# Building the mask bias on ScalarE with Relu, the scores scaled by 2^-90 through the query weights

**Profiler page.** The page is one execution under the profiler, slowest core; times in us unless marked ns, Lnnn a source line. Parts: engine busy times, 40 slices in busy tenths (PEclk is TensorE's granted clock), DMA queues, the critical chain, the costliest instruction groups (busy, mean ns, idle before and its releaser), DMA issues. The chain is left out here.

```text
span 1657.8 us, 28491 instructions
## 1 busy us (share of the span) xinstructions
PE 1624.9 (98%) x8164; PEld 1360.0 (82%) x8164; DVE 1099.7 (66%) x2483; ACT 732.6 (44%) x1439; POOL 586.5 (35%) x510
## 2 busy tenths in 40 slices
PE   8999999999999999999999999999999999999997
PEld 6888888888888888888878888888888888888876
DVE  5555454554566656665576787887887777887775
ACT  5554444454444444444324344344344344344343
POOL 0000000000000000000037677677777777777773
PEclk9999999999999999999999999999999999999999
DMA  7655555555556665666856666656666656666651
GB/s 291 221 198 188 186 191 179 189 202 189 206 188 222 206 212 179 219 219 212 297 205 198 206 197 198 211 191 198 206 196 200 213 190 199 211 191 199 205 183 53
DMA packets 195520, 333.33 MB, mean 201 GB/s; under 512 B 21520, under 2 KB 117264, under 8 KB 194576
## 3 DMA queue, kind: packets, MB, share of 16 engines
q1 hardware_dynamic: 188704, 317.02, 58.0%
q10 hardware_dynamic: 6768, 15.73, 2.5%
HBM read 272.11 MB, written 60.56 MB: 201 GB/s over the span
## 5 line engine op out<-in xcount | busy, mean ns | idle before, releaser
L436 DVE TENSOR_TENSOR adj_parts<-adj_raw,adj_parts 128x512 fp32r<-128x512 f32 x512 | 349.7, 691 | 315.4 <-ACT adj_parts L297 314.7
L297 ACT ACTIVATE adj_parts<-adj_raw 128x512 fp32r<-128x512 f32 x512 | 320.7, 631 | 392.8 <-PE aggP L574 389.5
L968 POOL TENSOR_TENSOR pm<-pm,adj 128x512 f32<-128x512 f32 x252 | 336.7, 1349 | 89.5 <-ACT pm L1054 80.1
L285 POOL TENSOR_TENSOR rstd<-veps,neg_half 128x1 f32<-128x1 f32 x32 | 18.0, 562 | 816.4 <-DVE veps L524 816.4
L973 POOL TENSOR_TENSOR flip_parts<-flip_raw,flip_parts 128x512 fp32r<-128x512 f32 x155 | 206.7, 1333 | 133.0 <-ACT flip_parts L1060 131.3
L1153 DVE CUSTOM_DVE_ANT_0 pm<-scoreP,bias 128x512 f32<-128x512 f32 x256 | 175.9, 687 | 100.3 <-PE scoreP L1261 92.2
L1054 ACT ACTIVATE pm<-pm,nmax 128x512 f32<-128x512 f32 x256 | 182.3, 713 | 110.5 <-DVE nmax L1162 110.5
L1276 PE MATMUL accP<-node_x,flip_parts 128*128 128x512 f32 x620 | 230.6, 406 | 0.0
L572 PE MATMUL aggP<-adj_parts,node_x 128*128 128x512 f32 x512 | 201.4, 393 | 7.7 <-DVE adj_parts L436 7.7
L1259 PE MATMUL scoreP<-node_h,q 128*128 128x512 f32 x512 | 204.5, 399 | 1.7 <-PEq L69 1.7
L572 PE MATMUL aggP<-adj_parts,node_h 128*128 128x512 f32 x512 | 202.2, 395 | 0.0
(11 more groups left out here) (180 smaller groups left out, 2654.3 us busy)
## 6 DMA issues: line engine op xcount, KB each, us to landing
adj_raw<-adjT SPq DMA_DIRECT2D x256, 512.0 KB, 3.4
adj<-adjN SPq DMA_DIRECT2D x128, 512.0 KB, 3.6
zd<-adj SPq DMA_DIRECT2D x155, 256.0 KB, 2.2
flip_raw<-zd SPq DMA_DIRECT2D x620, 64.0 KB, 2.1
x1T<-src_parts ACTq DMA_DIRECT2D x7, 1024.0 KB, 8.6
node_h<-x1T SPq DMA_DIRECT2D x14, 512.0 KB, 6.3
src_raw<-xT SPq DMA_DIRECT2D x8, 512.0 KB, 4.7
h1T<-outT ACTq DMA_DIRECT2D x8, 512.0 KB, 3.3
```

The lines of the kernel that those rows point to most:

```text
L297: return nc.scalar.activation(out, value, ACT.Copy)
L436: return nc.vector.tensor_tensor(out, value, high.bitcast(F32), ALU.subtract)
L968: return nc.gpsimd.tensor_tensor(pm[:, slot(a), :], pm[:, slot(a), :], adj[:, a, :], ALU.mult)
```

**Old kernel.**

| | before |
|---|---|
| median of 3 runs | 1659.62 us |
| the profiled execution | 1659.66 us, span 1657.8 us |
| PE busy | 1624.9 us (98%) |
| DVE busy | 1099.7 us (66%) |
| ACT busy | 732.6 us (44%) |
| POOL busy | 586.5 us (35%) |
| granted TensorE clock | 0.999 |

**Computes.**

```python
def _L0_gnn_ref(x, adj, W1, W2):            # the first layer
    h = relu(concat([x, adj @ x], axis=1) @ W1)
    return relu(concat([h, adj @ h], axis=1) @ W2)

def _L1_gnn_ref(x, S, W, U):                # the second, S = adj
    S = S + jnp.eye(n, dtype=S.dtype)
    h = x @ W
    scores = h @ U @ h.T
    mask = S > 0
    scores = jnp.where(mask, scores, -jnp.inf)
    att = jax.nn.softmax(scores, axis=-1)
    att = att * mask.astype(att.dtype)
    S_tilde = S * att
    return S_tilde @ h

x = _layernorm(x + _L0_gnn_ref(x, adj, W1, W2))
x = _layernorm(x + _L1_gnn_ref(x, adj, W, U))
```

**Patch.** The matrix M is multiplied by 2^-90 when its two parts are made, so queries and scores come out scaled by 2^-90. ScalarE makes the bias as Relu(1 - 2^126 * adj), which is 1 where the adjacency is zero and 0 where it is positive. VectorE's masking multiplies the scores by 2^90 and subtracts the bias where it added one. The bias instruction leaves VectorE's stream, where it stood behind the masking, for ScalarE's, where it stands between the exponential and the copy of the turned chunk. Counts, shapes and transfers of everything else stay.

```diff
+SMALL = 2.0 ** -90
+STEEP = 2.0 ** 126
...
-                    copy(M[:, :, HI, :], mP).then_inc(m_hi, 1)
+                    nc.scalar.activation(M[:, :, HI, :], mP, ACT.Copy, scale=SMALL).then_inc(m_hi, 1)
...
-                    low(M[:, :, LO, :], mP, M[:, :, HI, :]).then_inc(m_lo, 1)
+                    nc.vector.scalar_tensor_tensor(out=M[:, :, LO, :], in0=mP, scalar=SMALL,
+                                                   in1=M[:, :, HI, :].bitcast(F32), op0=ALU.mult,
+                                                   op1=ALU.subtract).then_inc(m_lo, 1)
...
                     exponential(a)
+                if live(k, s, -1):
+                    mask_bias(k, s, 1)
                 if of_pe(s, 9) and live(k, s, 9):
...
+            def mask_bias(k, s, ahead):
+
+                t, a = BODY * k + s + ahead, (s + ahead) % BODY
+                if not is_static(k) or t >= 2:
+                    act.wait_ge(masked, t - 1)
+                act.wait_ge(adj_ready, t + 1)
+                nc.scalar.activation(bias[:, a % 2, :], adj[:, a, :], ACT.Relu, bias=one[:, :], scale=-STEEP)\
+                    .then_inc(bias_ready, 1)
...
+            act.wait_ge(one_ready, 1)
+            mask_bias(0, 0, 0)
             walk(act, step)
...
-            def mask_bias(k, s, ahead):
-
-                t, a = BODY * k + s + ahead, (s + ahead) % BODY
-                if not is_static(k) or t >= 2:
-                    dve.wait_ge(masked, t - 1)
-                dve.wait_ge(adj_ready, t + 1)
-                nc.vector.tensor_scalar(bias[:, a % 2, :], adj[:, a, :], 0.0, -BIG, ALU.is_le, ALU.mult)\
-                    .then_inc(bias_ready, 1)
...
                     nc.vector.tensor_tensor_reduce(out=pm[:, slot(s), :], in0=scoreP[s % 4][:, :], in1=bias[:, s % 2, :],
-                                                   scale=1.0, scalar=-2.0 * BIG, op0=ALU.add, op1=ALU.max,
+                                                   scale=1.0 / SMALL, scalar=-2.0 * BIG, op0=ALU.subtract, op1=ALU.max,
                                                    accum_out=mx[:, u, c:c + 1]).then_inc(masked, 1)
...
-                if live(k, s, -1):
-                    mask_bias(k, s, 1)
...
-            mask_bias(0, 0, 0)
+            nc.vector.memset(one[:, :], 1.0).then_inc(one_ready, 1)
             walk(dve, step)
```

More of the change, by code:

```diff
@@ L785, in attention @@
         veps, rstd = sb("veps_att", [P, 2, 1], F32), sb("rstd_att", [P, 2, 1], F32)
+        one = sb("one", [P, 1], F32)
         scoreP = [ps(f"scoreP{i}") for i in range(4)]
@@ L796, in attention @@
         q_done, q_hi, q_lo = sem("q_done"), sem("q_hi"), sem("q_lo")
-        adj_ready, bias_ready = sem("adj_ready"), sem("bias_ready")
+        one_ready, adj_ready, bias_ready = sem("one_ready"), sem("adj_ready"), sem("bias_ready")
         scores_done, masked, mrow_ready, nmax_ready = (sem(n) for n in
```

**After the run.** The edit cost 3.4% of the run time.

The changed kernel takes 1715.77 us (median of 4 runs, 1715.62 to 1716.21) against 1659.48 us before (median of 4): 56.3 us more, a ratio of 1.034 with a 95% interval of 1.0322 to 1.0358. The forecast was 1653.5 us, with a range of 1648 to 1662.

The account below looks back on a forecast made before the run. The prediction took TensorE to bound the kernel where the change acts, and counted 6 of its 16.2 us of waits as won, with the scaling at no cost: 1659.6 - 6 = 1653.5 us, range 1648 to 1662.

Parts of the forecast that it names:

- TensorE bounds the attention part: Steady attention stretch: TensorE is busy 98.88 of 100 us, so at most about 1.1 us per 100 us can be won.
- VectorE's backlog: Attention part: TensorE's waits of 11.3 and 4.9 us hang on VectorE; relieving it by 184.8 us wins 6 us.
- ScalarE has room for the work: ScalarE's stream: takes about 20 us more per 100 us, 62 in all, and should still reach the turned copy before TensorE's transpose.
- The step that failed: Ahead of 90 turned-chunk copies: ScalarE idles 297.5 us, 3.3 each; three bias instructions take 1.9, so the copy stays in time.
- The duration of ScalarE's Relu: ScalarE's bias instruction: some 625 ns each, taken from its copy of the same shape from SBUF.
- The way to a slower kernel: Turned-chunk copies: ScalarE, behind masking and GpSimd's sign, comes 0.1 us late on each of 93, making 1669 us; chance of slower 0.12.
- the scaling by 2^-90 costs nothing: Matmuls and scaling: the same matmuls on other numbers, with two instructions changed once, at no cost.

**Why the prediction was wrong.**

The main cause of the outcome: the bias instruction brought its buffer's wait with it into ScalarE's stream, ahead of the copy of the turned chunk, the block that TensorE transposes and then multiplies once ScalarE has copied its high part and VectorE has made its low part. With two bias buffers, ScalarE may write the bias of chunk s+1 only when chunk s-1 is masked; in the steps with a turned chunk, that masking writes into the slot which TensorE's transposes of the same step have just read, so it starts when they end. Transposes, masking, bias and copy, of which copy and masking had run side by side, became one chain, and TensorE waited at its end: the copies started 1.52 us after their transposes in the mean for 0.05 before. With the same instruction, the same wait and the same two buffers, moved behind the copies, the kernel took 1651.42 us for the 1715.77 of the change; with four buffers at the old place, 1648.32.

Point by point:

- That TensorE bounds the attention part and VectorE's backlog makes its remaining waits: borne out. Relieving VectorE was worth 10.5 us with four bias buffers and 7.4 us with the bias behind the copies, both against 1658.85 us, where the forecast had taken 6. TensorE's two waits, 11.3 us for the low part of the turned chunk and 4.9 us for the weighted chunk, fell to 4.8 and 3.6 with four buffers and to 5.0 and 3.9 with the bias behind the copies.
- That ScalarE has room for the work: right. With the Relu added and no wait for the masking, the kernel took 1660.7 us against 1658.85 (interval of the ratio 1.0 to 1.0019).
- The step that failed: ScalarE idled 297.5 us ahead of 90 copies of the turned chunk, 3.3 us each, and the forecast let three bias instructions take 1.9 us of that, so that the copy would still come before the transposes had ended. It charged the instruction by its duration alone, and in the sum the wait that comes with it stood at nothing. The bias instruction of the copy's own step could not begin before the transposes had ended and the masking behind them was done, so the idle time ended ahead of it and no longer ahead of the copy: the 297.5 us became 0.0, the copy starting at once behind the bias, and the bias instructions themselves waited 239.5 us from 800 to 1600, 218.6 of them for the masking. The wait by itself, with no work added to the kernel before, made it 24.8 us slower, 1683.6 us for 1658.85.
- The duration of ScalarE's Relu, put at 625 ns after its copy of a chunk, was 722 ns. The exponential of the same shape, which like the Relu takes its bias from a tile, had taken 714 ns before the change and was the nearer row. This is small beside the rest.
- The way to a slower kernel was named (ScalarE in line behind the masking and late to the copies), but with a chance of 0.12 for any slower outcome and at 0.1 us on each of 93 copies, 1669 us. The copies came 1.47 us later in the mean, and the loss was 56.3 / 93 = 0.6 us for each, since TensorE's other work covers a part.
- That the scaling by 2^-90 costs nothing: consistent with the runs. Both faster kernels contain it, and TensorE's score matmuls took 400, 392 and 392 ns after the change, 399, 392 and 392 before. It wasn't run alone.

The wait alone makes 24.8 us and the work alone 1.9, while both together make 56.3, although VectorE is relieved in that kernel: they do not simply add up. The likely reason, read from the traces and not tested, is that the bias instruction's 0.72 us stand inside the chain only when the wait holds them there: with the wait alone the copies started 1.04 us after their transposes in the mean, with both 1.52. How much of the loss comes by the late copy of the turned chunk and how much by the copies of bounced chunks (those that go through DRAM) behind the same wait wasn't separated. The exponentials are a lesser suspect, as they still stand behind the wait when the bias is moved behind the copies, and nothing was lost there. TensorE's waits point to the turned chunk: those of its weight loads for it rose from 21.3 to 70.3 us over the attention part, those for the weighted chunk from 11.8 to 24.3.

**What to carry to other kernels.**

When an instruction moves to another engine, move its waits in thought as well: everything behind it in that in-order stream inherits them. Idle time ahead of an instruction can take in work only if the work may start before what ends the idle time; here both waited for the same transposes, the one through a buffer slot. If the wait can't go, put the instruction behind those that the bounding engine waits for, or give it more buffers, four for two here.

The Trainium skill, "Perfetto Trace Analysis", "Optimization Strategy", says that the same gap repeated on the engine that should be full can mean too few buffers. By that rule more buffers help, and this case's runs agree (1648.32 us with four, 1715.77 with two), but they also show that place alone does nearly as much (1651.42).

**What the runs showed of the hardware.**

VectorE's bias instruction before took 740 ns in the mean, but that is a mean of short and long ones. The view of the tile `bias` in the kernel before:

```profile
L1117 DVE TENSOR_SCALAR bias<-adj x256: 416/428/1529, 846.1 to 1621.5; 128x512 bf16<-128x512 f32 x128
```

Its median was 0.43 us, its longest 1.53. It took 0.42 us at 1205.26 and 1222.82, where GpSimd was idle, and 1.41 us at 1210.89, where GpSimd was multiplying. From 1000 to 1500 us, 78 of them began with GpSimd idle and took 0.42 to 0.60 us; 82 began with GpSimd at work on a chunk, 78 of these took over 0.60 us, and their median was 1.09. ScalarE's was steady:

```profile
L1064 ACT ACTIVATE bias<-adj,one x256: 706/724/729, 846.5 to 1676.3; 128x512 bf16<-128x512 f32 x128
```

With VectorE's gone, GpSimd's weighting also fell, from 1351 to 1296 ns. The Trainium skill, "SBUF — State Buffer", "SBUF: two separate sides", says that VectorE in its two-port modes and GpSimd take one pair of ports as an exclusive lock and the loser waits in full; the spread of VectorE's durations beside GpSimd agrees with it, though no run here took GpSimd away to show it. ScalarE, by the same section, never waits for anyone at its ports, and its 706 to 729 ns agree.
